# Window bookkeeping of a two-layer GNN moved from VectorE to GpSimd, x1 stored in six parts, and the two first source one-hots set around the bf16 subtractions

**Profile.** The page is one execution under the profiler, slowest core; times in us unless marked ns, Lnnn a source line. Parts: engine busy times, 40 slices in busy tenths (PEclk is TensorE's granted clock), DMA queues, the critical chain, the costliest instruction groups (busy, mean ns, idle before and its releaser), DMA issues.

```text
span 824.9 us, 22015 instructions
## 1 busy us (share of the span) xinstructions
PE 649.2 (79%) x7618; PEld 604.5 (73%) x7618; DVE 579.9 (70%) x1816; ACT 251.4 (30%) x656; POOL 568.2 (69%) x554
## 2 busy tenths in 40 slices
PE   3236897989898414988988988898898988889862
PEld 2234786979798214988988988798898888889852
DVE  4999589979796889766666656566575665666365
ACT  0326565757573382111111111111111111111105
POOL 7775777767756207677777777777777777777730
PEclk9555999999999756999999999999999999999965
DMA  8724232322221021111111111111111111111112
GB/s 210 184 80 124 77 81 73 79 69 72 76 61 23 0 78 31 49 51 51 49 50 51 49 51 50 50 49 50 51 50 49 50 51 50 48 51 51 51 29 79
DMA packets 34316, 52.11 MB, mean 63 GB/s; under 512 B 9931, under 2 KB 23986, under 8 KB 34290
## 3 DMA queue, kind: packets, MB, share of 16 engines
q0 software_dynamic: 17792, 36.47, 16.8%
q1 hardware_dynamic: 13132, 11.50, 5.0%
q10 hardware_dynamic: 3366, 3.84, 2.1%
HBM read 46.16 MB, written 5.60 MB: 63 GB/s over the span
## 4 chain that ended last, share of the span: by engine, by line
POOL 31%; DVE 25%; issue 23%; PE 8%; DMA 7%; DVEq 3%; ACT 2%; POOLq 1%; ACTq 0%
POOL keys_room L491 28%; DVE keys_room L1033 7%; DMA keys_room<-x_dram,idx 7%; PE misc L841 4%; DVE oh_src L1032 3%; DVE sum L1054 3%; PE ring_ps L858 2%; DVE Y L1054 2%; DVEq L1054 1%; DVE stats L1189 1%; DVE keys_room L984 1%; DVEq L1007 1%; POOL late L442 1%; POOL room L425 1%; PE ring_ps L803 1%
## 5 line engine op out<-in xcount | busy, mean ns | idle before, releaser
L491 POOL DMA_INDIRECT keys_room<-x_dram,idx x364 | 370.1, 1017 | 150.8 <-issue 141.7
L841 PE MATMUL misc<-Xparts,sum 128*128 128x128 bf16 x3900 | 248.4, 226 | 15.9 <-DVE Xparts L1227 15.7
L841 PEld LDWEIGHTS misc<-Xparts,sum 128*128 128x128 bf16 x3900 | 241.1, 102 | 17.5 <-issue 16.2
L1207 DVE TENSOR_TENSOR sum<-misc,node_id 128x3200 bf16<-128x3200 f32 x54 | 188.3, 3491 | 80.4 <-PE misc L829 58.9
L858 PE MATMUL ring_ps<-room,keys_room 128*128 128x96 f32 x832 | 133.8, 288 | 50.6 <-DMA keys_room<-x_dram,idx 50.5
L745 PE MATMUL z_ps<-room,Xparts 128*128 128x216 bf16 x1200 | 154.0, 261 | 12.5 <-DVE Y L1054 12.4
L442 POOL DMA_INDIRECT late<-xs_dram,idx x128 | 122.9, 960 | 54.1 <-issue 43.0
L858 PEld LDWEIGHTS ring_ps<-room,keys_room 128*128 128x128 f32 x832 | 110.9, 194 | 64.7 <-DMA keys_room<-x_dram,idx 63.1
L649 ACT COPY late<-ring_ps 128x384 f32<-128x384 f32 x104 | 49.8, 479 | 315.1 <-PE ring_ps L858 315.1
L568 ACT CAST room<-ring_ps 128x300 bf16<-128x300 f32 x288 | 114.9, 410 | 62.6 <-PE ring_ps L736 52.5
L745 PEld LDWEIGHTS z_ps<-room,Xparts 128*128 128x128 bf16 x1200 | 114.7, 99 | 23.8 <-DVE Y L1054 14.1
(11 more groups left out here) (171 smaller groups left out, 439.6 us busy)
## 6 DMA issues: line engine op xcount, KB each, us to landing
keys_room<-x_dram,idx POOLq DMA_INDIRECT x364, 2.5
room<-in_edge_type_dram SPq DMA_DIRECT2D x39, 128.0 KB, 2.9
late<-xs_dram,idx POOLq DMA_INDIRECT x128
room<-in_edge_type_dram ACTq DMA_DIRECT2D x12, 128.0 KB, 4.3
x_dram<-Xs SPq DMA_DIRECT2D x3, 512.0 KB
out_dram<-Y SPq DMA_DIRECT2D x24, 64.0 KB
xs_dram<-Xparts SPq DMA_DIRECT2D x1, 1248.0 KB
xs_dram<-Xparts SPq DMA_DIRECT2D x1, 1056.0 KB
```

The lines of the kernel that those rows point to most:

```text
L491: g.indirect_dma_start(G[:, q, :], None, x1_dram[:, :], bass.IndirectOffsetOnAxis(ap=idx[:, b, j:j + 1], axis=0)).then_inc(s_g[q], 16)
L841: last = t.matmul(misc[0][:, 0:D], oh_pick[:, n, c // 3, :], Xp[c % 3][:, c // 3, :], start=(c == 0), stop=(c == 3 * HB - 1))
L1207: v.tensor_tensor(oh_pick[:, n, :, :], misc[1][:, n * P:(n + 1) * P].unsqueeze(1).to_broadcast([P, HB, P]), node_id[:, :].unsqueeze(2).to_ ...
```

**Starting point.**

| what | value |
|---|---|
| median of 3 runs (range) | 824.57 us (824.17 to 826.0) |
| the profiled execution: its time, its span | 826.75 us, 824.9 us |
| busy PE, DVE, ACT, POOL | 649.2, 579.9, 251.4, 568.2 us |
| chain that ended last, by engine | POOL 31%, DVE 25%, issue 23%, PE 8%, DMA 7% |
| costliest on that chain | L491 POOL indirect DMA, 28% |
| L491 POOL DMA_INDIRECT x364 | 370.1 us busy, mean 1017 ns |
| L425 POOL TENSOR_SCALAR, 128x1024 bf16 from int32, x13 | 45.2 us busy, mean 3486 ns |
| L1207 DVE one-hot of sources, 128x3200 bf16 from f32, x54 | 188.3 us busy, mean 3491 ns |

**Computes.**

```python
# layer 0
h = x @ W
msg = h[src] * (dinv[src] * dinv[dst])[:, None]
agg = segment_sum(msg, dst) + b
y = relu(agg)
y = gamma * (y - mean(y, 0)) * rsqrt(var(y, 0) + 1e-5) + beta
x1 = layernorm(x + y)
# layer 1
coef = w_comp[etype]                       # 8 bases
msg = sum(x1[src] @ weight[b] * coef[:, b][:, None] for b in range(8)) * norm
out = layernorm(x1 + relu(segment_sum(msg, dst) + bias))
```

**Patch.**

- In the first layer DVE no longer makes the next pass's `relw`, `base_row`, keys, `ohw` part and `base_two`; POOL does, after its last gathers of the pass. POOL has no fused operation here and takes more instructions for the same values; the one-hots take 12, one for each node of the window.
- `ohw` and the bases for the second layer are made by POOL after `coef` and ahead of its wait for the stored x1, and for the pass after it at the end of the second layer.
- x1 is stored in six parts instead of three (and the tail block as before).
- Of the two first one-hots of sources, one is now made ahead of the subtractions and one behind them; the increment that lets PE fetch the first sources comes ahead of the first residual instead of behind it.

```diff
-    X1_PARTS = 3
+    X1_PARTS = 6
...
+            def window_one_hots(tiles):
+
+                for j in range(WIN):
+                    last = g.tensor_scalar(ohw[:, :, j].rearrange("p (m t) -> p m t", m=NB)[:, :, tiles],
+                                           relw[:, :].rearrange("p (m t) -> p m t", m=NB)[:, :, tiles],
+                                           float(j), None, ALU.is_equal)
+                last.then_inc(s_ohw, 1)
+
+            def next_windows():
+
+                g.tensor_scalar(relw[:, :], relw[:, :], float(-WIN), None, ALU.add).then_inc(s_tail, 1)
+                g.tensor_scalar(base_row[:, :], base_row[:, :], float(WIN), float(LAST_BASE),
+                                ALU.add, ALU.min).then_inc(s_tail, 1)
+
+            def keys_of_next_pass(w):
+
+                pool.wait_ge(s_stage0, w * NB + NB)
+                pool.wait_ge(s_stagei, w * NB + NB)
+                pool.sem_inc(s_turn)
+                next_windows()
+                pool.wait_ge(s_tail, w * TAIL + 2)
+                pool.sem_inc(s_turn)
+                g.tensor_scalar(valid[:, :], relw[:, :], 0.0, None, ALU.is_ge).then_inc(s_tail, 1)
+                g.tensor_scalar(past[:, :], relw[:, :], float(WIN), None, ALU.is_ge).then_inc(s_tail, 1)
+                g.tensor_scalar(keylo[:, 0, :], src_hi[:, :], float(WIN), 1.0, ALU.mult, ALU.add).then_inc(s_tail, 1)
+                pool.wait_ge(s_tail, w * TAIL + 5)
+                pool.sem_inc(s_turn)
+                g.tensor_tensor(valid[:, :], valid[:, :], past[:, :], ALU.subtract).then_inc(s_tail, 1)
+                g.tensor_tensor(keylo[:, 0, :], keylo[:, 0, :], relw[:, :], ALU.add).then_inc(s_tail, 1)
+                pool.wait_ge(s_tail, w * TAIL + 7)
+                pool.sem_inc(s_turn)
+                g.tensor_tensor(keylo[:, 0, :], keylo[:, 0, :], valid[:, :], ALU.mult).then_inc(s_key, 1)
+                window_one_hots(slice(BATCH, SPAN))
+                pool.wait_ge(s_key, w + 2)
+                pool.wait_ge(s_zadd, w * (2 * NB) + (2 * NB + 2))
+                pool.sem_inc(s_turn)
+                two = base_row[:, :].rearrange("p (k u) -> p k u", u=2)
+                g.tensor_scalar(span_row[:, :], base_row[:, :], 4096.0, None, ALU.mult).then_inc(s_tail, 1)
+                pool.wait_ge(s_tail, w * TAIL + 8)
+                pool.sem_inc(s_turn)
+                pair = lambda row: row[:, :].rearrange("p (k u) -> p k u", u=2)
+                g.tensor_tensor(pair(span_row)[:, :, 0:1], pair(span_row)[:, :, 1:2], pair(base_row)[:, :, 0:1],
+                                ALU.add).then_inc(s_tail, 1)
+                pool.wait_ge(s_tail, w * TAIL + 9)
+                pool.sem_inc(s_turn)
+                g.tensor_copy(base_two[:, :].unsqueeze(2), pair(span_row)[:, :, 0:1]).then_inc(s_two, 1)
...
-                pool.wait_ge(s_key, w + 2)
-                pool.sem_inc(s_turn)
+                keys_of_next_pass(w)
...
+            pool.wait_ge(s_two, n_pass + 1)
+            pool.wait_ge(s_ohw, n_pass + 1)
+            pool.sem_inc(s_turn)
+            g.tensor_copy(relw[:, :], rel[:, :]).then_inc(s_tail, 1)
+            g.tensor_copy(base_row[:, :], base_row0[:, :]).then_inc(s_tail, 1)
+            g.tensor_copy(base_i[:, :], base_row0[:, :]).then_inc(s_bases, 1)
+            pool.wait_ge(s_tail, n_pass * TAIL + 2)
+            pool.sem_inc(s_turn)
+            window_one_hots(slice(0, SPAN))
...
+                pool.wait_ge(s_S, (w + 1) * (2 * RINGS))
+                pool.sem_inc(s_turn)
+                next_windows()
+                pool.wait_ge(s_tail, n_pass * TAIL + w * 2 + 4)
+                pool.sem_inc(s_turn)
+                window_one_hots(slice(0, SPAN))
+                pool.wait_ge(s_add, (w + 1) * STEPS + 1)
+                pool.sem_inc(s_turn)
+                g.tensor_copy(base_i[:, :], base_row[:, :]).then_inc(s_bases, 1)
...
+                dve.wait_ge(s_two, w + 1)
...
-                        dve.wait_ge(s_stage0, w * NB + NB)
-                        dve.wait_ge(s_stagei, w * NB + NB)
-                        dve.wait_ge(s_zadd, w * (2 * NB) + (2 * NB))
-                        loop.restart()
-                        next_windows()
-                        make_keys()
-                dve.wait_ge(s_zadd, w * (2 * NB) + (2 * NB + 4))
-                loop.restart()
-                loop.done(pair_starts())
...
+            dve.sem_inc(s_ohpick, 2)
             dve.wait_ge(s_xbeta, 1)
             residual(0, lambda ps_cols, hs: v.tensor_tensor(Y[:, hs, :], ps_cols, X[:, hs, :], ALU.add))
 
...
                                 ALU.is_equal).then_inc(s_ohpick, 1)
 
             dve.wait_ge(s_y, QH)
-            dve.sem_inc(s_ohpick, 2)
-            for n in range(2):
-                one_hot_of_sources(0, 0, n)
-            v.tensor_copy(relw[:, :], rel[:, :])
-            v.tensor_copy(base_row[:, :], base_row0[:, :])
-            done(v.tensor_copy(base_i[:, :], base_row0[:, :]))
+            one_hot_of_sources(0, 0, 0)
             dve.sem_inc(s_add, 1)
 
             dve.wait_ge(s_x1, HB)
...
             for half, hs in enumerate(halves):
                 dve.wait_ge(s_x1p, 2 + half + 1)
                 v.tensor_tensor(Xp[2][:, hs, :], Y[:, hs, :], Xp[1][:, hs, :], ALU.subtract).then_inc(s_x1d, 1)
+            one_hot_of_sources(0, 0, 1)
...
-                window_one_hots(slice(0, SPAN))
                 dve.wait_ge(s_ohw, n_pass + w + 2)
+                dve.wait_ge(s_bases, w + 1)
...
-                dve.wait_ge(s_add, w * STEPS + (RINGS - 1) + 1)
-                loop.restart()
-                next_windows()
...
-                dve.wait_ge(s_add, (w + 1) * STEPS + 1)
-                loop.restart()
-                next_starts()
```

More of the change, by code:

```diff
@@ L74, in gnn_kernel @@
     EARLY = 7
-    X1_PARTS = 3
+    X1_PARTS = 6
     QH = -(-HB // 4)
+    TAIL = 9
     ADD_STEPS = 13
@@ L197, in gnn_kernel @@
         int_a, at = inside(tables, at, I32, TILES)
+        past, _ = inside(tables, 4 * TILES, F32, TILES)
         node_cnt, at = inside(tables, at, F32, ITEMS)
@@ L293, in gnn_kernel @@
         s_merge = sem("s_merge")
+        s_tail = sem("s_tail")
+        s_two = sem("s_two")
+        s_bases = sem("s_bases")
         s_bnorm = sem("s_bnorm")
@@ L987, in _ @@
                 loop.done(v.tensor_scalar(base_t[:, :], base_t[:, :], float(WIN), float(LAST_BASE), ALU.add, ALU.min))
[L989 to L996, removed]
             def pair_starts():
@@ L1080, in make_keys @@
                 window_one_hots(slice(BATCH, SPAN))
-            pair_starts()
+            pair_starts().then_inc(s_two, 1)
             dve.wait_ge(s_deg, 1)
```

**Forecast.** The serial stretch between the layers was to shrink, with POOL's gathers pacing the second layer's middle unchanged. Gains of 8.3 and 5.3 us made 13.6, less 5 for mutual delay: 8.6 net, and 0.5 at the end; 815.5 us, range 810.5 to 821.5.

**After the run.** Run time went up by 2.5%.

The changed kernel took 845.51 us (845.13 to 845.66, 4 runs) against 824.62 us for the kernel before: a ratio of 1.025, 95% interval 1.0232 to 1.0267, so it is 20.9 us slower. Its profiled execution spans 843.8 us.

What follows compares the result with a forecast made beforehand.

Steps and rivals of the forecast that it cites:

- the merge of the first layer's two sums comes 8.3 us earlier: End of the first layer: adds start 4.6 us earlier and `base_two` gives back 3.7 us, together 8.3 us.
- PE's first pick starts 13.6 us earlier: Start of the second layer: PE's first pick, at 319.82 us before, could start 13.6 us earlier.
- 5.3 us from the order of the one-hots, the copies and the sources: Path to PE's first pick: one one-hot (3.4), the copies (1.2) and the wait for sources (0.7) leave it.
- 416 columns on POOL cost 0.8 to 1.5 us: POOL between the layers: cost per 416 columns, putting the long one-hots at 12 to 18 us, ending at 298 to 310.
- 9.1 were forecast: Whole kernel: 8.6 us gained net between the layers and 0.5 at the end, predicted 815.5 us.
- 5 us off: Between the layers: DVE's subtractions and POOL's one-hots delay each other by some microseconds; 5 us deducted, leaving 8.6 net.
- 0.5 us more or less: End of the kernel, where POOL's one-hots run beside the last LayerNorm: 0.5 us either way.
- The strongest way to slower: Second layer's start: late beta add, one-hots hold the gathers until 318 us; 828 us; chance of slower 0.08.

**Why the prediction was wrong.**

The main cause: the change made POOL write the second layer's target one-hots (`ohw`, 416 columns for each node of the window) as twelve compares whose outputs lie 24 bytes apart, 2.7 to 2.9 us each. Of the 20.9 us lost, 9.5 (1.15% of 824.6) are what the twelve between the layers cost beyond their price on DVE, since they hold the gathers of x1, and 10.4 (1.26%) come from the twelve at the end, made for a further pass, which go on when all else is done. With the last twelve left out the ratio to the kernel before fell from 1.025 to 1.0124, with the first twelve given back to DVE as well to 1.0009. With all of them on POOL but written contiguously, 1.28 us each, the ratio was 0.9957; that kernel leaves out the order in which the later product reads them, so it shows the price and is no kernel to use.

Point by point, with what was forecast first:

- *Without the next pass's keys on DVE, and with `base_two` (3.5 us) off its path, the merge of the first layer's two sums comes 8.3 us earlier.* Right: 264.76 against 272.96 us, 8.2.
- *PE's first pick starts 13.6 us earlier.* It started 1.7 us earlier. Of the 8.2 us, 7.7 were still there at the BatchNorm's square root. Behind it two one-column products of DVE waited for POOL's beta add and `coef` multiply and took 5.57 and 5.88 us instead of 0.16 each, and the last store of x1 went out 3.4 us later than before. This collision stands nowhere in the forecast. The other part, 5.3 us from the order of the one-hots, the copies and the sources, did come (5.1 us: from the last store of x1 to the pick it was 319.82 - 305.08 = 14.7 us before and 318.11 - 308.52 = 9.6 us after).
- *416 columns on POOL cost 0.8 to 1.5 us, so its twelve long one-hots take 12 to 18 us and end at 298 to 310, and the twelve short ones of 128 columns take about 5.* This is the step that failed, a term that was sized too small. The bound came from a contiguous compare (3.49 us for 1024 columns) and a contiguous multiply, and the layout was left out. The same instruction took 1.28 us written contiguously and 2.69 to 2.87 us with its step. The dozen took 34.40 us and ended at 325.88; the short ones took 12.0 us, which also made it start later, at 291.5 instead of 286. (The terms as forecast add up to 298 to 304, not to 310.) This term is not all that was wrong. With the contiguous one-hots the kernel took 0.9957 of the time, 3.5 us less where 9.1 were forecast, and there `bn_shift` still took 5.88 us beside the `coef` multiply.
- *DVE's subtractions and POOL's one-hots delay each other; 5 us off.* Blocking was expected, from `base_two`'s 3.51 us beside the `coef` multiply, but of the wrong instructions. The two pairs of subtractions that split x1 into bf16 parts took 3.55 and 3.83 us beside the one-hots (3.56 each before). What was blocked was the two tiny products, for 11.1 us together.
- *At the end of the kernel 0.5 us more or less.* It was 10.4 us of loss. At 1.5 us each the last twelve would have ended at about 823, ahead of the last LayerNorm at 829.7; at 2.7 us they end at 837.5. The same term, sized too small, decided it.
- *The strongest way to slower: POOL's beta add comes late for the residual and its one-hots hold the gathers until 318 us, 828 us.* The hold of the gathers was named; it lasted until 326. The beta add did its harm by blocking DVE's products, not by being late itself, and the end of the kernel was not in this rival.

Another reading would be that the late one-hots delayed `S`, the product of one-hots and `coef` that PE needs for every tile. The rows speak against it: the first `S` started at 326.22 us in the changed kernel and at 326.11 before, and with the one-hots given back to DVE it started at 329.62, while that kernel was the faster one.

By the trace the blocking of the two products cost little or nothing in the changed kernel, since POOL waited for neither of them and its one-hots held the gathers to 326 us in any case. No run tried this in the changed kernel itself. The blocking decides what the idea is worth once the long one-hots are off POOL: with the second layer's one-hots back on DVE, and POOL's beta add, its `coef` multiply and the clearing of `picks` ahead of the keys, the kernel took 0.9881 of the time of the kernel before, 9.9 us less. With only the add and the multiply moved it took 1.0025, because ScalarE then waited 10.88 us for the clearing.

**What to carry to other kernels.**

Price work for another engine by an instruction with the same access steps, not only the same columns: here an output step of 24 bytes more than doubled POOL's time. Then lay its whole queue out in time: what it holds up at its end (the gathers), what still runs when the kernel is otherwise done, and which small clear or add of it another engine waits for behind the new work. And ask which instructions run beside its long two-input ones, however small they are.

**What the runs showed of the hardware.**

- POOL tensor_scalar, 128 partitions by 416 columns f32 to bf16, compare: 1.28 us with contiguous output, 2.69 to 2.87 us with a step of 12 elements (averages over twelve). The Trainium skill, "GPSIMD Engine Reference", Performance pitfalls for Q7 kernels, puts half more time per element on *reads* with a step over 8 bytes. Here the read was contiguous, the write had the step, and the factor was 2.1 to 2.2.
- POOL tensor_scalar of 416 f32 columns took 1.25 to 1.28 us with add or is_ge, but 0.54 us with multiply and add by constants; a tensor_tensor of the same size took 1.07 us. Why was not tried.
- A DVE operation with two SBUF inputs ended with the POOL tensor_tensor beside it: 5.57 and 5.88 us for one column, 0.16 us when nothing of that kind ran. By the Trainium skill, "SBUF — State Buffer", Who interferes with whom, a VectorE instruction with two SBUF inputs contends with a GpSimd one that reads SBUF, and what is contended for is an exclusive lock; the trace agrees for these. It shows no such lock for other instructions with two SBUF inputs beside POOL's compares, which also read SBUF: the same product took 0.16 us there in the kernel with the add, the multiply and the clearing moved ahead, seven merges took 4.18 us (3.90 with POOL idle) and the subtractions 3.55 and 3.83 us (3.56 before), while single POOL compares there stretched from 2.75 to as much as 3.92 us. The measurement decides: beside POOL's tensor_scalar DVE was hardly held up here, beside its tensor_tensor it was.
- Beside DVE's one 128x4992 compare to bf16 (5.34 us) a gather of POOL's took 5.87 us instead of 0.94 with the one-hots back on DVE; in the kernel before one took 4.96 us.
